# A four-layer megakernel on eight cores: the GpSimd product of scan states and C, with its two operands in the other order

## The chip, the cores and the metric

One Trainium2 chip, all 8 NeuronCores. Each core computes 4 of the 32 images and no core waits for another. The metric is the device time in microseconds (us) of the slowest core, the median of several executions.

## The reference

The input x is (32, 32, 56, 56) in float32. Four residual layers follow each other; `_gn` normalises each channel of each image over its 56 x 56 pixels.

```python
x = x + L0(gn(x))   # 3x3 conv to 4 ranks x 32 channels, mixed by a softmax over ranks
x = x + L1(gn(x))   # two Mamba branches over the 3136 tokens of an image
x = x + L2(gn(x))   # depthwise 5x5 convolution
x = x + L3(gn(x))   # recurrences of 9-tap conv1d down, up, right and left
...
def _mamba(...):    # per token t; d is one of 64 channels, n one of 16 states
    h  = exp(dt[d] * A[d, n]) * h + dt[d] * u[d] * B[n]
    ys = sum over n of h[d, n] * C[n]
    y  = ys + u * D_skip
```

The change concerns the product h[d, n] * C[n] of layer L1.

## The kernel before

**Layout.** Layer L1 is cut into chunks of T = 448 tokens of one image: 7 pieces of the sequence x 4 images = 28 chunks, j = 0 to 27. The two branches, 64 channels and 16 states make 2048 scans for a chunk. They are worked in 8 units of 128 partitions x DG = 2 blocks x 448 tokens, u = 0 to 7; gu = 8j + u counts the units, 224 in all. The 32 partitions of a quarter hold 32 channels of one state.

**One unit.** ScalarE writes the decays exp(dt A) into PSUM (`decay`, two ACTIVATE, L1058). The input dt u B goes into a slot of `DB`. It is made by VectorE for five units of a chunk (`times_b`, L1167, the row of B in PSUM and dt u in SBUF) and by GpSimd for the other three (`times_b` of `gpsimd`, L1250), for which ScalarE has first copied the row of B from PSUM to `BS` (L1030). VectorE runs the recurrence with TENSOR_TENSOR_SCAN (L1181) into `HS`. GpSimd then multiplies the states by C (`times_c`, L713) into one of four slots of `HC`. TensorE sums `HC` over the states (`add_states`, L875, two units at a time) into the bank Y.

**Shapes.** `HS` is [8 units, 2 blocks, 449]: 449 because the first column of a block carries the state put in; the product reads columns 1 to 448 of both blocks. A row of C is 448 long in `CS` and is read twice, once for each block, by an access pattern whose block step is zero (`unsqueeze(1).to_broadcast([P, DG, T])`). `HC` is contiguous, 896 long. In L1250 the row of B in `BS` is the first operand with such a pattern, dt u (blocks 896 apart in `DDB`) the second, and the output goes to blocks of `DB` 449 apart, from column 1. All operands are float32.

**GpSimd's queue.** In a chunk it runs, in an order written out by hand, 8 `times_c`, 3 `times_b`, 4 products or sums of 128 x 448 (`sp_rest` L1214, `log_full` L1221, `dt_sum` L1230, `dtu` L1237, which prepare dt and dt u of a later chunk) and 2 small copies of the carried state (`keep`, L1261). `log_full` at u = 7 waits for ScalarE's L985.

**TensorE's queue.** It is in order as well. At u = 0 it runs `add_states` of the last two units of the chunk before, and only then, at u = 1, `dt_proj` (L811), whose result ScalarE fetches (`dt_raw`, L959) before the decays of the units that follow. The spread of a row of B (`spread_b`, L861) uses one bank, which VectorE's L1167 or ScalarE's L1030 must have read before the next. In between lie pieces of the neighbouring layers (`between`): the norm and projection (L1386 to L1422) and, in two of every four chunks, the depthwise convolution (L1487).

**The last product** (gu = 223) is given to VectorE by the same function: `times_c(v, GU - 1, s_last)`.

Of the kernel before, what the change touches and what calls it, by code (L numbers as in the profile page):

```python
# [21 lines left out]
ALU = mybir.AluOpType  # L22
# [8 lines left out]
P = 128  # L31
# [387 lines left out]
T = 448  # L419
# [9 lines left out]
DG = DI // DB_  # L429
QUADS = BR * DG  # L430
UNITS_M = NG * BR
# [11 lines left out]
HALF_UNITS = UNITS_M // 2  # L443
C_SLOTS = 3
# [29 lines left out]
def scan_programs(nc, I, M, arena, early, bank, pairs, XH, XM, ksel, beta, s_xh, s_silu, s_om, s_ab, s_bc, between):  # L474
# [44 lines left out]
    HS = arena.cut(UNITS_M, DG, T1)  # L519
    HC = arena.cut(4, DG, T)  # L520
    DB = arena.cut(DB_SLOTS, DG, T1)
    DDB = arena.cut(2, QUADS, 2 * T).rearrange("p k q (a t) -> p k q a t", a=2)
    CS = arena.cut(C_SLOTS, HALF_UNITS, T)
# [153 lines left out]
    def ge(eng, sem, n):  # L677
        if n > 0:
            eng.wait_ge(sem, n)
# [24 lines left out]
    def times_c(eng, gu, signal):  # L704
        if gu < 0:
            return
        g = gu // HALF_UNITS
        eng.wait_ge(s_scan, gu + 1)
        if gu % HALF_UNITS == 0 or signal is s_last:
            eng.wait_ge(s_cld[g % C_SLOTS], C_LOAD * (g // C_SLOTS + 1))  # L710

        ge(eng, s_sum, (gu - 4) // 2 + 1)
        eng.tensor_tensor(HC[:, gu % 4, :, :], HS[:, gu % UNITS_M, :, 1:],  # L713
                          CS[:, g % C_SLOTS, gu % HALF_UNITS, :].unsqueeze(1).to_broadcast([P, DG, T]), ALU.mult).then_inc(signal, 1)

    def sync(sp):
        def load_xs(k):
# [407 lines left out]
    def vector(v):  # L1125
# [67 lines left out]
        for j in range(J):  # L1193
            for u in range(UNITS_M):
# [8 lines left out]
                if u == 7:  # L1203
                    silu_denominators(j + 3)

        times_c(v, GU - 1, s_last)
        gate(J - 1)

    def gpsimd(pool):
# [64 lines left out]
        for j in range(J):  # L1274
            for u in range(UNITS_M):
                times_c(pool, j * UNITS_M + u - 1, s_hc)
                if u == HALF_UNITS:
                    keep(j, 0)
                if u == 1:
                    keep(j - 1, 1)  # L1280
                if u == 5:
                    sp_rest(j + 2)
                if u == 7:
                    log_full(j + 2)
                    dt_sum(j + 2)
                if u in POOL_AT:
                    ahead, unit = POOL_AT[u]
                    times_b((j + ahead) * UNITS_M + unit)
                if u == 0 and j > 0:
                    dtu(j + 1)  # L1290
# [872 lines left out]
```

## Time and profile before

| what | value |
|---|---|
| median of 3 runs | 1138.11 us (1135.04 to 1139.5) |
| the profiled execution, its time | 1139.33 us |
| the profiled execution, span of its slowest cores (0 and 3) | 1137.5 us |
| spans of the 8 cores | 1128.1 to 1137.5 us |
| mean granted TensorE clock of the cores | 0.835 to 0.852 of full speed |
| busy in the span (core 3): PE, DVE, ACT, POOL | 860.4, 802.5, 772.6, 733.0 us |

The profile is of core 3. PE is TensorE, DVE VectorE, ACT ScalarE, POOL GpSimd, SP the queue that issues DMAs. Busy times are of instructions; waiting isn't counted. The time of the execution is 1.8 us above the span of its slowest core.

### The profile page before, as it was taken

The page shows a single profiled execution, that of the slowest core. Times are in us where ns is not written, and L with a number is a line of the kernel's source. Part 1 is how long each engine was busy: PE and PEld are TensorE (multiplying, and loading weights), DVE is VectorE, ACT ScalarE, POOL GpSimd, SP SyncE. Part 2 cuts the span into 40 slices and gives each one's busy share as a digit, 9 for nine tenths or more (in the row PEclk, how much of TensorE's full clock was granted, in tenths as well). Part 3 has the DMA queues.
Part 4 walks back from the last instruction along what each step waited for, and adds up shares of the span by engine and source line. Part 5 has one row for each costly group of instructions (what it writes and reads, how often), then busy time and mean ns, then how long its engine had stood idle before and what let it go on. Part 6 is the DMA issues. An engine that isn't in the chain of part 4 may idle for free. (4 is left out here: it accounts for less than half of the span.)

```text
span 1137.5 us, 19333 instructions; the slowest of 8 cores (1128.1 to 1137.5 us)
## 1 busy us (share of the span) xinstructions
PE 860.4 (76%) x6733; PEld 355.9 (31%) x6733; DVE 802.5 (71%) x914; ACT 772.6 (68%) x1766; POOL 733.0 (64%) x494
## 2 busy tenths in 40 slices
PE   0899657766668768777876787687667879999995
PEld 0444212211122112212211221222112347766773
DVE  4254159988998999999899989999988642222222
ACT  1156768878877887787788878877854268644276
POOL 4200049999999999999999999999997200000001
PEclk9989857868877788988887877888777989999998
DMA  6900178787788777888788777877772100000001
GB/s 144 187 1 1 35 173 173 171 177 161 174 178 175 175 168 165 174 178 173 156 174 183 174 166 173 174 172 168 169 162 51 24 1 2 3 3 2 3 2 58
DMA packets 45364, 136.60 MB, mean 120 GB/s; under 512 B 12792, under 2 KB 18802, under 8 KB 45010
## 3 DMA queue, kind: packets, MB, share of 16 engines
q1 hardware_dynamic: 45266, 135.36, 54.1%
q8 instruction: 53, 0.87, 0.3%
q14 instruction: 45, 0.37, 0.1%
HBM read 107.81 MB, written 16.11 MB: 109 GB/s over the span
## 5 line engine op out<-in xcount | busy, mean ns | idle before, releaser
L1181 DVE TENSOR_TENSOR_SCAN a_arena<-k_pair,a_arena 128x898 f32<-128x898 f32 x224 | 448.7, 2016 | 22.8 <-ACT k_pair L1058 16.7
L713 POOL TENSOR_TENSOR a_arena<-a_arena 128x896 f32<-128x896 f32 x223 | 428.5, 1934 | 15.9 <-PE k_bank L875 9.2
L1058 ACT ACTIVATE k_pair<-a_arena,a_a_neg 128x448 f32<-128x448 f32 x448 | 265.4, 626 | 11.8 <-DVE a_arena L1181 9.5
L861 PE MATMUL k_bank<-a_B,a_sel 96*128 96x448 bf16 x224 | 100.1, 447 | 165.0 <-ACT a_BS L1030 89.2
L1167 DVE TENSOR_TENSOR a_arena<-k_bank,a_arena 128x896 f32<-128x896 f32 x140 | 150.5, 1075 | 26.6 <-DMA a_arena<-dd_scratch 13.2
L1250 POOL TENSOR_TENSOR a_arena<-a_BS,a_arena 128x896 f32<-128x896 f32 x84 | 149.4, 1779 | 0.9 <-ACT a_BS L1030 0.9
L1806 POOL TENSOR_TENSOR d_OUT<-d_OUT,d_X3BC 128x896 f32<-128x896 f32 x3 | 6.3, 2085 | 220.9 <-ACT d_OUT L1940 220.9
L875 PE MATMUL k_bank<-a_arena,k_ksel 128*32 128x448 f32 x896 | 133.2, 677 | 10.4 <-POOL a_arena L713 8.7
L861 PEld LDWEIGHTS k_bank<-a_B,a_sel 96*128 96x128 bf16 x224 | 23.6, 105 | 302.1 <-ACT a_BS L1030 155.7
L247 PE MATMUL k_bank<-a_arena 96*128 96x448 f32 x168 | 70.8, 578 | 32.0 <-DMA a_arena<-a_arena 32.0
L1813 PE MATMUL k_bank<-d_warm 128*128 128x448 bf16 (+1 forms) x266 | 92.3, 376 | 0.0
L1487 PE MATMUL k_bank<-k_X,k_w_d 64*64 64x208 f32 (+7 forms) x414 | 86.5, 387 | 0.0
L312 ACT ACTIVATE k_X<-a_XH 32x112 f32<-32x112 f32 x112 | 45.3, 404 | 58.2 <-DVE a_XH L357 55.7
L2014 DVE TENSOR_TENSOR d_ROWS_T<-k_pair,d_ROWS_T 128x56 f32<-128x56 f32 x109 | 23.6, 217 | 77.3 <-PE k_pair L1864 77.3
L2014 DVE TENSOR_TENSOR d_COLS_T<-k_pair,d_COLS_T 128x56 f32<-128x56 f32 x109 | 23.6, 217 | 76.8 <-PE k_pair L1864 76.8
L1825 PE MATMUL k_pair<-d_BIASED,d_eye 128*64 128x56 f32 x872 | 63.4, 224 | 0.9 <-ACT d_BIASED L1913 0.9
L1864 PE MATMUL k_pair<-d_COLS_T,d_wr 128*64 128x52 f32 (+1 forms) x1308 | 60.9, 228 | 0.0
L1864 PE MATMUL k_pair<-d_ROWS_T,d_wr 128*64 128x52 f32 (+1 forms) x1308 | 60.9, 228 | 0.0
L811 PE MATMUL k_bank<-a_arena,a_w_dtp 128*128 128x448 f32 x56 | 51.3, 1020 | 6.3 <-DVE a_arena L1135 6.3
L352 DVE TENSOR_TENSOR a_arena<-k_bank,a_arena 128x448 f32<-128x448 f32 x28 | 17.4, 624 | 54.7 <-PE k_bank L247 54.7
L247 PEld LDWEIGHTS k_bank<-a_arena 96*128 96x128 f32 x168 | 33.2, 203 | 68.3 <-issue 62.9
L1487 PEld LDWEIGHTS k_bank<-k_X,k_w_d 64*64 64x64 f32 (+1 forms) x414 | 37.8, 156 | 53.3 <-issue 52.4
(196 smaller groups left out, 1464.6 us busy)
## 6 DMA issues: line engine op xcount, KB each, us to landing
a_arena<-c_scratch SPq DMA_DIRECT2D x224, 224.0 KB, 6.0
a_arena<-dd_scratch SPq DMA_DIRECT2D x108, 448.0 KB, 8.2
dd_scratch<-a_arena SPq DMA_DIRECT2D x28, 448.0 KB, 3.2
a_arena<-a_XH SPq DMA_DIRECT2D x112, 56.0 KB, 6.9
a_arena<-a_arena SPq DMA_DIRECT2D x12, 232.0 KB, 11.7
a_arena<-a_arena SPq DMA_DIRECT2D x12, 174.0 KB, 15.0
a_arena<-dd_scratch SPq DMA_DIRECT2D x8, 224.0 KB, 6.3
a_arena<-cw_scratch SPq DMA_DIRECT2D x4, 392.0 KB, 6.9
```

Source lines behind the costliest of these rows:

```text
L247: ins = nc.tensor.matmul(CV[u % 3][:, 0:CHW], wconv[:, kw, :], stv[:, i, c * ROWS:(c + 1) * ROWS, kw:kw + W], start=(kw == 0), stop=(kw == 2))
L713: eng.tensor_tensor(HC[:, gu % 4, :, :], HS[:, gu % UNITS_M, :, 1:], CS[:, g % C_SLOTS, gu % HALF_UNITS, :].unsqueeze(1).to_broadcast([P, ...
L861: nc.tensor.matmul(BK[:, 0:T], sel[:, u, :], B3[:, k % 2, :], start=True, stop=True).then_inc(s_bsp, 1)
L875: ins = nc.tensor.matmul(Y[C * q:C * (q + 1), 0:T], ssum[:, :], HC[:, gu % 4, q % DG, :], start=False, stop=(pair % NG == NG - 1))
L1058: ins = nc.scalar.activation(decays(gu, dg), DDB[:, k % 2, br * DG + dg, 0, :], ACT.Exp, scale=a_neg[:, a:a + 1])
L1167: nc.vector.tensor_tensor(DB[:, gu % DB_SLOTS, :, 1:], BK[:, 0:T].unsqueeze(1).to_broadcast([P, DG, T]), DDB[:, k % 2, br * DG:(br + 1) * ...
L1181: nc.vector.tensor_tensor_scan(h, pairs[gu % 2][:, DA_AT:DA_AT + DG * T1], b, 0.0, ALU.mult, ALU.add).then_inc(s_scan, 1)
L1250: nc.gpsimd.tensor_tensor(DB[:, gu % DB_SLOTS, :, 1:], row.unsqueeze(1).to_broadcast([P, DG, T]), DDB[:, k % 2, br * DG:(br + 1) * DG, 1, ...
L1487: ins = nc.tensor.matmul(to[:, :, w0 * B:w1 * B], w_d[src, t, dst], rhs[:, :, (w0 + band) * B:(w1 + band) * B], start=(n == 0), stop=(n == ...
L1813: nc.tensor.matmul(IDLE[:, 0:width], warm[:, 0:P], warm[:, 0:width], start=True, stop=True)
L1825: nc.tensor.matmul(CV[n % 2][m0:m0 + HALF_M, 0:STEP], eye[:, m0:m0 + HALF_M], BIASED[:, p % 2, at:at + STEP], start=True, stop=False)
L1864: ins = nc.tensor.matmul(CV[n % 2][m0:m0 + HALF_M, lo * B:hi * B], w, buf[:, at + (lo + band) * B:at + (hi + band) * B], start=False, stop ...
```

## The change

The two inputs of the product with C change places. Shapes, data, output, waits and the order of instructions stay. As the function is shared, the one call on VectorE changes too.

```diff
         ge(eng, s_sum, (gu - 4) // 2 + 1)
-        eng.tensor_tensor(HC[:, gu % 4, :, :], HS[:, gu % UNITS_M, :, 1:],
-                          CS[:, g % C_SLOTS, gu % HALF_UNITS, :].unsqueeze(1).to_broadcast([P, DG, T]), ALU.mult).then_inc(signal, 1)
+        eng.tensor_tensor(HC[:, gu % 4, :, :], CS[:, g % C_SLOTS, gu % HALF_UNITS, :].unsqueeze(1).to_broadcast([P, DG, T]),
+                          HS[:, gu % UNITS_M, :, 1:], ALU.mult).then_inc(signal, 1)
```

## Rows read from the trace of the kernel before

**Rows 1.** Busy time of each engine (and instructions) in three stretches of the span.

```profile
core 3: us, PE busy (x) PEld busy (x) DVE busy (x) ACT busy (x) POOL busy (x), PEclk, DMA share, GB/s
60.00:160.00 100.00, 80.65 (x245) 34.49 (x243) 34.01 (x87) 59.24 (x135) 8.76 (x9) 0.84 0.17 42
160.00:880.00 720.00, 519.42 (x2518) 154.13 (x2522) 668.21 (x510) 560.43 (x1247) 690.36 (x460) 0.80 0.76 167
880.00:1137.00 257.00, 232.32 (x3896) 154.38 (x3888) 79.76 (x288) 142.26 (x363) 14.42 (x7) 0.96 0.03 11
```

**Rows 2.** The same view cut by chunks: chunks 8 to 11 (core 3).

```profile
365.36:390.41 25.05, 18.39 (x82) 4.97 (x82) 24.03 (x19) 21.70 (x48) 25.02 (x17) 0.80 0.76 170
390.41:416.78 26.37, 16.93 (x82) 4.73 (x81) 25.55 (x24) 21.33 (x47) 26.21 (x20) 0.87 0.84 184
416.78:442.59 25.81, 20.48 (x104) 6.47 (x104) 23.56 (x18) 19.65 (x45) 23.90 (x16) 0.80 0.76 168
442.59:468.96 26.37, 21.24 (x105) 6.75 (x105) 23.73 (x18) 19.97 (x46) 25.08 (x18) 0.81 0.77 165
```

**Rows 3.** Groups by shape on POOL, whole span: count, busy us, mean ns, idle before.

```profile
L713 POOL TENSOR_TENSOR a_arena<-a_arena 128x896 f32<-128x896 f32 x223 | 428.5, 1934 | 15.9 <-PE k_bank L875 9.2 <-DVE a_arena L1181 6.7
L1250 POOL TENSOR_TENSOR a_arena<-a_BS,a_arena 128x896 f32<-128x896 f32 x84 | 149.4, 1779 | 0.9 <-ACT a_BS L1030 0.9
...
L1237 POOL TENSOR_TENSOR a_arena<-a_arena 128x448 f32<-128x448 f32 x28 | 31.8, 1135 | 0.2
...
L224 POOL TENSOR_TENSOR a_arena<-a_arena 128x3136 f32<-128x3136 f32 x1 | 6.8, 6782 | 0.2 <-DVE a_arena L384 0.2
...
L1806 POOL TENSOR_TENSOR d_OUT<-d_OUT,d_X3BC 128x896 f32<-128x896 f32 x3 | 6.3, 2085 | 220.9 <-ACT d_OUT L1940 220.9
...
L1462 POOL TENSOR_TENSOR k_w_d<-k_ksel,k_taps 128x1280 f32<-128x1280 f32 x1 | 2.3, 2340 | 20.7 <-DMA k_taps<-in_taps 20.7
```

**Rows 4.** Duration ns min/median/max of L713, then of L1250, on POOL.

```profile
L713 POOL TENSOR_TENSOR a_arena<-a_arena x223: 1913/1932/1973, 163.1 to 874.7; 128x896 f32<-128x896 f32 x112
L713 DVE TENSOR_TENSOR a_arena<-a_arena x1: 1093/1093/1093, 878.5 to 878.5; 128x896 f32<-128x896 f32 x1
...
L1250 POOL TENSOR_TENSOR a_arena<-a_BS,a_arena x84: 1762/1778/1804, 161.3 to 867.9; 128x896 f32<-128x896 f32 x84
```

**Rows 5.** POOL in order of time: start us, us.

```profile
398.32 1.93 POOL L713 TENSOR_TENSOR a_arena<-a_arena 128x896 f32<-128x896 f32 x1
400.21 1.80 POOL L1250 TENSOR_TENSOR a_arena<-a_BS,a_arena 128x896 f32<-128x896 f32 x1
401.95 3.83 POOL L713 TENSOR_TENSOR a_arena<-a_arena 128x896 f32<-128x896 f32 x2
```

**Rows 6.** Waits of POOL, chunks 10 and 11: us in total, times, longest.

```profile
POOL a_TEMPS L1221 <- ACT a_TEMPS L985: 1.6, 2, 0.8
POOL a_arena L713 <- PE k_bank L875: 1.5, 2, 1.1
```

**Rows 7.** Waits of VectorE from 160 to 880 us.

```profile
DVE a_arena L1181 <- ACT k_pair L1058: 16.7, 27, 2.9
DVE a_arena L1167 <- DMA a_arena<-dd_scratch: 13.2, 11, 2.6
DVE a_arena L1167 <- PE k_bank L861: 11.8, 15, 1.6
DVE a_arena L1181 <- issue: 5.7, 12, 0.6
```

**Rows 8.** All engines in order of time, chunk 15 (idle before, releaser in brackets).

```profile
562.36 0.54 ACT L1006 ACTIVATE a_B<-k_bank 32x448 bf16<-32x448 f32 x1 [1.65 <-PE k_bank L830]
...
567.86 1.09 DVE L1167 TENSOR_TENSOR a_arena<-k_bank,a_arena 128x896 f32<-128x896 f32 x1 [1.13 <-PE k_bank L861]
...
571.01 1.14 POOL L1221 TENSOR_TENSOR a_TEMPS<-a_TEMPS 128x448 f32<-128x448 f32 x1 [0.83 <-ACT a_TEMPS L985]
...
575.30 1.72 PE L875 MATMUL k_bank<-a_arena,k_ksel 128*32 128x448 f32 x8 [0.49 <-POOL a_arena L713]
```

**Rows 9.** Scans of VectorE: min/median/max ns, first and last start.

```profile
L1181 DVE TENSOR_TENSOR_SCAN a_arena<-k_pair,a_arena x224: 1997/2016/2028, 160.1 to 876.4; 128x898 f32<-128x898 f32 x112
```

## The prediction

> **What bounds the kernel now.** I read the busy time by stretch first. GpSimd's work with C lies wholly in the stage from 160 to 880 us; there GpSimd is busy 690.4 of 720 us (96%), VectorE 668.2 (93%), ScalarE 560.4 (78%), TensorE 519.4 (72%) [rows 1]. After 880 us GpSimd has seven instructions, so nothing of the change reaches that far but the moment at which the stage ends. The stage's pace is that of the scans: 224 of them start between 160.1 and 876.4 us [rows 9], 716.3 / 223 = 3.21 us each, 25.7 us a chunk.
>
> Then the same view cut by chunks, since a mean hides which engine sets the pace where. The chunks come in groups of four. In the first two (25.05 + 26.37 = 51.42 us) GpSimd is busy 25.02 + 26.21 = 51.23 us: it never rests. VectorE is busy 24.03 + 25.55 = 49.58 us there and has 1.8 us left. In the other two (25.81 + 26.37 = 52.18 us) GpSimd is busy 48.98 us and VectorE 47.29 us, and TensorE has its largest share, 41.7 us [rows 2]. The waits of GpSimd in these two add to 3.1 us, for ScalarE's L985 and for slots of `HC` that TensorE's L875 frees [rows 6]. So GpSimd bounds one half of the stage, and in the other half the pace comes from a ring through TensorE and ScalarE.
>
> The timeline of such a chunk shows the ring: ScalarE waits 1.65 us for TensorE at 562.36, VectorE 1.13 us for a spread row at 567.86, GpSimd 0.83 us for ScalarE at 571.01; from there three GpSimd instructions later TensorE's `add_states` waits 0.49 us for the product at 575.30 [rows 8], and behind it on TensorE stands `dt_proj`, on which ScalarE's next decays hang, and on them the scans. VectorE's idle time in the stage never names GpSimd: it is put down to the decays (16.7 us), the DMA of dt (13.2), the spread rows (11.8) and issue (5.7) [rows 7]. GpSimd acts on it only through TensorE's order and through `dtu`, which starts that DMA.
>
> **The change, step by step.**
>
> *Step 1, one product.* The trace has no product of these states with the row first. Two forms of 128 x 896 bracket the question. With the row second (L713) one takes 1934 ns; L1250, which also reads a repeated 448-long row and a two-block operand, but the row first, takes 1779 ns [rows 3]. The spreads are 1913 to 1973 and 1762 to 1804 ns, so the two don't overlap over 223 and 84 instructions, whatever ran beside them and whichever slot they used [rows 4]. The starts say the same: from 398.32 to 400.21 one L713 holds the engine 1.89 us, from 400.21 to 401.95 one L1250 holds it 1.74 us [rows 5]. The Trainium skill ("Perfetto Trace Analysis", GPSIMD Engine Instruction) asks for just that, spacing of starts rather than reported durations; the trace agrees within 0.01 us on the difference of 0.15.
>
> Is it the order that makes the 155 ns? Other differences stand beside it: L713 reads from column 1 of 449 and writes contiguously, L1250 reads blocks 896 apart and writes from column 1 of 449. A third pair of rows gives the price of no advantage at all: L1806, 896 elements without any repeated row, takes 2085 ns, and 448 contiguous elements take 1135 ns, a slope of (2085 - 1135) / 448 = 2.12 ns an element and 185 ns fixed. L224, which adds a repeated row as second operand in rows of 56, comes to (6782 - 185) / 3136 = 2.10, so there a repeated row in second place gained nothing. L1462, a repeated row first (and single values repeated second), comes to (2340 - 185) / 1280 = 1.68 [rows 3]. By the same measure L713 is 1.95 and L1250 1.78. The two forms with a repeated row first are the fastest two of this list. I take L1250's 1779 ns, so -155 ns. Bounds: L1462's rate gives 185 + 896 x 1.68 = 1690 ns (-244); the other side is L1806's 2085 ns (+151), if what L713 has over L1806 comes from the states standing first.
>
> The Trainium skill ("GPSIMD Engine Reference", Instruction dispatch) says that the two read streams share one SBUF port by turns, which sets a floor of about 2.5 cycles an element for two inputs. An estimate from it and the page's 1.2 GHz is 896 x 2.5 / 1.2 = 1867 ns. By that rule the order doesn't matter and the change gives nothing; L713's 1934 ns obeys it, L1250's 1779 ns lies below that floor. It is the second rival below, whose numbers come from rows.
>
> *Step 2, a chunk.* Eight products: 8 x 0.155 = 1.24 us less on GpSimd. Where it never rests, two chunks would shorten by 2.48 us if all else followed. VectorE has 1.8 us left in the same two chunks, so 1.8 is the cap; it also hands over with TensorE and ScalarE and won't close every gap. I take 1.1 us for the two. In the other two chunks GpSimd already rests 3.1 us, and on the ring between the wait for L985 and `add_states` lies one product: 0.155 us a chunk, 0.3 for the two. Together 1.4 us for four chunks.
>
> *Step 3, the stage.* 28 chunks are seven groups: 7 x 1.4 = 10 us. Lower bound with the faster product: only the ring's share, 7 x 0.3 = 2 us. Upper bound: VectorE's whole 1.8 us in the first two, and 1 us of the ring's slack (the dt DMA starts earlier by up to 1.2 us, against 13.2 us of waits [rows 7], 0.5 us a chunk) in the others: 7 x 2.8 = 20 us.
>
> *Step 4, the rest.* The one product on VectorE (1093 ns [rows 4]) is read from SBUF twice in either order; I cost it at nothing, and even a tenth of it is 0.1 us. DMAs, semaphores and the queues are those of before. The stages before 160 and after 880 us keep their length.
>
> Sum: the profiled execution, 1139.3 us, less 10 gives 1129; it stood 1.2 us above the median of the runs, so 1128 as a median.
>
> **Rivals.**
>
> *A. The product gets faster, but the stage doesn't follow.* Once GpSimd has slack, VectorE (49.6 of 51.4 us) and the ring set the pace, and less than 5 us comes of it: 1134 to 1138 us. For it: VectorE's small reserve, and that no wait of VectorE names GpSimd [rows 7]. Against it: 51.23 us of work in 51.42 us can't be another engine's pace.
>
> *B. The order changes nothing.* The 155 ns belong to the output pattern or the column offset of the states, which stay. L713 remains at 1934 ns, the time at 1138 us. For it: L713 is itself 151 ns faster than L1806 with the row in second place, so something other than "row first" matters [rows 3]. Against it: L1462.
>
> *C. It gets slower.* The states, read from an odd column, are a good first operand and a bad second one, and the product goes to L1806's 2085 ns: +0.151 x 8 = 1.21 us a chunk. The two chunks without rest take it in full, 2.4 us; the other two have 3.1 us of rest, but it stands at two fixed waits and hides perhaps 2 of the 2.4 us. 7 x (2.4 + 0.4) = 20 us: 1158 us. It decides for "slower" from about +45 ns a product (7 x 2 x 8 x 0.045 = 5 us). For it: only that L713's advantage over L1806 has no other named owner. Against it: L1250 reads a second operand of two blocks at full advantage.
>
> *D. All of GpSimd's gain reaches the end:* 28 x 1.24 = 35 us, 1103 us. VectorE's busy time forbids it in the first half of each group [rows 2].
>
> **How the numbers follow.** What a measurement of this kernel can tell from no change is about 0.5%, 5.7 us. Forecast (product at 1.69 to 1.82 us, and more than 5.7 us gained) 0.45; A 0.15; B 0.22; C 0.16; D 0.02. Faster: forecast and D, 0.47. Same: A, B and the mild end of C, 0.39. Slower: 0.14. The likeliest case alone spans 1118 to 1132 us, from the upper bound of 20 to a little over the 5.7 that sets it apart. The range for the whole takes in A and B, and the mild end of C: 1117 to 1143 us; what is left out is C's full price, D and a little above the upper bound, under 0.2 together.
>
> **What would show it.** Step 1: the group L713 on POOL at 1780 ns, with L1250, L1237 and L1806 unchanged. Rival B leaves it at 1934, C lifts it over 1980. Step 2: in the first two chunks of a group GpSimd gets idle time it didn't have, about 1.4 us in two chunks, and VectorE's idle time shrinks from 1.8 to about 0.7 us; TensorE's waits for L713 shrink. Step 3: scans start every 3.17 us in place of 3.21. If the product reads 1780 and the scans still start every 3.21 us, rival A holds. The forecast would be most wrong if the row's place had no effect of its own, or if a new wait for the spread rows takes VectorE's last reserve.

## The result, and the profile after

| kernel | median us | ratio to before (95%) |
|---|---|---|
| before, 12 runs | 1138.55 | |
| changed, 12 runs | 1135.25 | 0.9973 (0.9963 to 0.9984) |

The change takes 3.3 us, 0.27%, where 10 us were forecast. That is less than the 0.5% which the prediction called the bound of "faster", and it is real. The forecast time, 1128, is missed by 7 us; the time lies in the stated range.

The page after shows the group of the product with C where it was. Groups by shape on GpSimd, to be read beside [rows 3]:

```profile
L713 POOL TENSOR_TENSOR a_arena<-a_arena 128x896 f32<-128x896 f32 x223 | 428.2, 1932 | 15.2 <-PE k_bank L875 10.5 <-DVE a_arena L1181 2.4 <-DMA a_arena<-c_scratch 2.3
L1250 POOL TENSOR_TENSOR a_arena<-a_BS,a_arena 128x896 f32<-128x896 f32 x84 | 149.1, 1775 | 0.9 <-DMA a_arena<-dd_scratch 0.9
```

A mean of 1932 ns against 1934. Whoever stops here concludes that the order does nothing. The next view of the same line gives minimum, median and maximum, to be read beside [rows 4]:

```profile
L713 POOL TENSOR_TENSOR a_arena<-a_arena x223: 1758/2062/2112, 164.4 to 870.0; 128x896 f32<-128x896 f32 x112
L713 DVE TENSOR_TENSOR a_arena<-a_arena x1: 1093/1093/1093, 873.7 to 873.7; 128x896 f32<-128x896 f32 x1
```

Before, all 223 products lay between 1913 and 1973 ns. Now there are two levels. In order of time they alternate: on core 3 the even units (0, 2, 4, 6) take 2090 ns on average and the odd ones 1775, (2090 + 1775) / 2 = 1932.5. The change made every second product some 157 ns faster and the others as much slower. The timeline shows both beside each other, 2.10 us for an even unit (405.16), 1.78 for the odd one behind it (408.30):

```profile
405.16 2.10 POOL L713 TENSOR_TENSOR a_arena<-a_arena 128x896 f32<-128x896 f32 x1
407.21 1.14 POOL L1214 TENSOR_TENSOR a_TEMPS<-a_TEMPS 128x448 f32<-128x448 f32 x1
408.30 1.78 POOL L713 TENSOR_TENSOR a_arena<-a_arena 128x896 f32<-128x896 f32 x1
```

Cut by chunks, chunks 8 and 9 of the core shown last 24.88 and 26.42 us, GpSimd again without rest; against [rows 2] nothing has moved that a sum would show:

```profile
core 7: us, PE busy (x) PEld busy (x) DVE busy (x) ACT busy (x) POOL busy (x), PEclk, DMA share, GB/s
363.10:387.98 24.88, 18.79 (x82) 5.17 (x82) 24.03 (x19) 21.67 (x48) 24.86 (x17) 0.79 0.79 174
387.98:414.40 26.42, 18.04 (x81) 4.89 (x81) 25.57 (x24) 21.33 (x47) 26.26 (x19) 0.78 0.79 173
```

So two questions were open. What sets the two levels? And why does a change that leaves GpSimd's sum alone take 3 us?

### The profile page after: what moved, and what is told of

It is laid out like the page before. It is cut to its first block and busy times, and to the rows that moved or that the text cites. A ratio compares the mean times of both kernels' runs of the same rounds, so it can differ in the third digit from the quotient of the medians.

```text
span 1132.8 us, 19333 instructions; the slowest of 8 cores (1124.9 to 1132.8 us)
## 1 busy us (share of the span) xinstructions
PE 863.1 (76%) x6733; PEld 357.3 (32%) x6733; DVE 802.1 (71%) x914; ACT 772.0 (68%) x1766; POOL 732.4 (65%) x494
## 5 line engine op out<-in xcount | busy, mean ns | idle before, releaser
L713 POOL TENSOR_TENSOR a_arena<-a_arena 128x896 f32<-128x896 f32 x223 | 428.2, 1932 | 15.2 <-PE k_bank L875 10.5
L1058 ACT ACTIVATE k_pair<-a_arena,a_a_neg 128x448 f32<-128x448 f32 x448 | 265.1, 625 | 9.4 <-DVE a_arena L1181 9.1
L1250 POOL TENSOR_TENSOR a_arena<-a_BS,a_arena 128x896 f32<-128x896 f32 x84 | 149.1, 1775 | 0.9 <-DMA a_arena<-dd_scratch 0.9
L875 PE MATMUL k_bank<-a_arena,k_ksel 128*32 128x448 f32 x896 | 130.5, 664 | 18.1 <-POOL a_arena L713 15.6
L1864 PEld LDWEIGHTS k_pair<-d_COLS_T,d_wr 128*64 128x64 f32 x1308 | 46.9, 137 | 21.8 <-DVE d_COLS_T L2014 21.6
L1864 PEld LDWEIGHTS k_pair<-d_ROWS_T,d_wr 128*64 128x64 f32 x1308 | 46.9, 137 | 21.7 <-DVE d_ROWS_T L2014 21.7
```

The costliest lines, as they stand in the source:

```text
L713: eng.tensor_tensor(HC[:, gu % 4, :, :], CS[:, g % C_SLOTS, gu % HALF_UNITS, :].unsqueeze(1).to_broadcast([P, DG, T]), HS[:, gu % UNITS_M, ...
L875: ins = nc.tensor.matmul(Y[C * q:C * (q + 1), 0:T], ssum[:, :], HC[:, gu % 4, q % DG, :], start=False, stop=(pair % NG == NG - 1))
L1058: ins = nc.scalar.activation(decays(gu, dg), DDB[:, k % 2, br * DG + dg, 0, :], ACT.Exp, scale=a_neg[:, a:a + 1])
L1250: nc.gpsimd.tensor_tensor(DB[:, gu % DB_SLOTS, :, 1:], row.unsqueeze(1).to_broadcast([P, DG, T]), DDB[:, k % 2, br * DG:(br + 1) * DG, 1, ...
L1864: ins = nc.tensor.matmul(CV[n % 2][m0:m0 + HALF_M, lo * B:hi * B], w, buf[:, at + (lo + band) * B:at + (hi + band) * B], start=False, stop ...
```

## What sets the rate: experiments on addresses

**The theory.** States and C lie in one tile, the arena, so the distance between them doesn't depend on where it starts; bytes are counted from its start. A unit of states is 898 words of 4 bytes long and a block 449, so the two blocks that a product reads start at bytes 4 and 8 (modulo 16) in even units and at 12 and 0 in odd ones. A row of C always starts at 8. Take the distance from the first operand to the second, modulo 16, for the two blocks:

| kernel | even units | odd units |
|---|---|---|
| before (states, then C) | 4 and 0 | 12 and 8 |
| changed (C, then states) | 12 and 0 | 4 and 8 |
| L1250 (B at 0, then dt u at 8) | 8 and 8 | 8 and 8 |
| L1214, L1221, L1230, L1237 (448 long) | 0 | 0 |

The row of L1250 alone crosses from one tile to another (`BS` and the arena); it takes both to start at a multiple of 16, which no run here shows, though its 1779 ns fit.

If 4 and 8 are fast and 0 and 12 slow, every row of this table falls into place. Before, each product had one fast and one slow block, in even and in odd units alike, which is why nothing in [rows 4] betrayed the addresses. The swap turns the sign of each distance: 0 and 8 stay, 4 and 12 change places. I call this theory P. Its rivals, R in the expectations: the parity of the slot, or the second operand's own place (R2); and that the repeated row must come first.

**e1, C moved by 8 bytes.** Median 1141.2 us, ratio 1.0038 (1.0006 to 1.0069).

```diff
+    arena.cut(2)
     CS = arena.cut(C_SLOTS, HALF_UNITS, T)
+    arena.cut(2)
```

> The changed kernel with the rows of C moved on by 8 bytes in SBUF, nothing else. Theory P (the rate of a GpSimd product depends on how far the second operand starts behind the first, modulo 16 bytes: 4 or 8 is fast, 0 or 12 slow): the pattern of the changed kernel turns round, even units about 1775 ns and odd units about 2090. Rival R (the second operand's own column, or the parity of the unit's slot, sets the rate): even units stay at 2090, odd at 1775. Time, if the product of unit 7, alone on the ring from log_full to add_states, sets the pace: 0.31 us a chunk more than the changed kernel, 28 x 0.31 = 9 us at most, about 1139 to 1144 us; if only the mean of the products counts: 1135, as the changed kernel.

```profile
L715 POOL TENSOR_TENSOR a_arena<-a_arena x223: 1761/1810/2117, 173.6 to 888.6; 128x896 f32<-128x896 f32 x112
```

The line cannot say which units are which; in order of time the pattern has turned round, about 1775 ns in the even units and 2087 in the odd ones. (112 of the 223 products are of even units, so the median is the slowest of the fast ones here, and was the fastest of the slow ones before.) Neither parity nor the states' own place has changed, so both rivals fall.

**e2, two unused words behind each unit of states.**

```diff
-    HS = arena.cut(UNITS_M, DG, T1)
+    HS = arena.cut(UNITS_M, DG * T1 + 2)[:, :, 0:DG * T1].rearrange("p u (d t) -> p u d t", d=DG)
```

> The changed kernel with two unused words behind each unit of states, so that all units start at the same place modulo 16 bytes. Theory P: every product is slow, 2090 ns, distances 12 and 0. Rival R by slot parity: still 2090 and 1775. Time by the prediction's rival C: GpSimd has 1.2 us more a chunk than before, 1158 us; if the ring alone counts: 28 x 0.155 = 4 us over before, 1143.

**e3, e2's edit and e1's together.**

> The changed kernel with both, the two words behind each unit and C moved on by 8 bytes. Theory P: every product is fast, 1775 ns, distances 4 and 8. Rival R by the second operand's own column: all 2090. Time by steps 2 and 3 of the prediction (155 ns off each product): 1128 us, 2 to 20 us under before. If the ring alone counts, whose product is already fast in the changed kernel: 1134 to 1135.

**e4, the states first, as before, with e2's edit and C moved by 4 bytes.**

> The kernel before, states still first, with the two words behind each unit and C moved on by 4 bytes. Theory P: distances 8 and 4, every product 1775 ns with the order of before, and the time of e3. A theory by which the row must be first for the fast rate: 1932 ns or more.

Duration of L713 in e2, and of the same product, which an added line makes L715, in e3 and in e4 (minimum, median, maximum):

```profile
L713 POOL TENSOR_TENSOR a_arena<-a_arena x223: 2072/2092/2140, 163.7 to 891.5; 128x896 f32<-128x896 f32 x112
```

```profile
L715 POOL TENSOR_TENSOR a_arena<-a_arena x223: 1758/1771/1803, 162.1 to 864.0; 128x896 f32<-128x896 f32 x112
```

```profile
L715 POOL TENSOR_TENSOR a_arena<-a_arena x223: 1763/1774/1792, 161.7 to 866.0; 128x896 f32<-128x896 f32 x112
```

One level each: all slow in e2, all fast in e3, and all fast in e4, whose order is that of before. The order of the operands has no effect of its own; it was the sign of the distance. The times: e2 1157.79 us, 1.0193 (1.0157 to 1.0228); e3 1129.3 us, 0.9930 (0.9904 to 0.9956); e4 1131.07 us, 0.9930 (0.9897 to 0.9963).

**e11, the kernel before with e1's edit, a control.**

> The kernel before with the rows of C moved on by 8 bytes: a control. Theory P: each product still has one block at a fast distance and one at a slow one (12 and 8 in even units, 4 and 0 in odd ones), so 1932 ns uniformly, and 1138 us. A theory by which the place of C itself matters: other durations.

```profile
L715 POOL TENSOR_TENSOR a_arena<-a_arena x223: 1912/1927/1965, 163.7 to 871.5; 128x896 f32<-128x896 f32 x112
```

One level, 1928 ns on average, and 1137.69 us, 0.9992 (0.9957 to 1.0028): no effect of moving C by itself is seen.

**e7, the distance alone.** 35 extra products (the expectation says 46) on a tile of ones, in GpSimd's idle time.

```diff
+        for w in range(4):
+            tt(at(2, 0), at(0, w), at(1, w), ALU.mult).then_inc(s_g, 1)
...
+        for w in range(4):
+            tt(at(2, 0), at(0, w), at(1, w + 1), ALU.mult).then_inc(s_g, 1)
...
```

> The kernel before with 46 extra products on GpSimd on a tile of ones in its idle time ahead of the scans, 448 elements unless said. Second operand behind the first by 0, 4, 8, 12 bytes modulo 16, each at four places of the first. Theory P: 4 and 8 take about 980 ns, 0 and 12 about 1135, at every place; multiples of 16 bytes as 0; the place of the output adds nothing; 896 elements at 0 take 2085 and at 8 1780. Theory R2 (the second operand's own place counts): each group of four mixes both levels. A single value repeated: 970 ns, wherever it stands.

Distances 0 (L1283), 4 (L1286), 8 (L1289) and 12 bytes (L1292), each at four places of the first operand:

```profile
L1283 POOL TENSOR_TENSOR a_G<-a_G x4: 1129/1132/1144, 55.5 to 59.1; 128x448 f32<-128x448 f32 x4
```

```profile
L1286 POOL TENSOR_TENSOR a_G<-a_G x4: 972/978/979, 60.4 to 63.5; 128x448 f32<-128x448 f32 x4
```

```profile
L1289 POOL TENSOR_TENSOR a_G<-a_G x4: 973/976/976, 64.6 to 67.7; 128x448 f32<-128x448 f32 x4
```

```profile
L1292 POOL TENSOR_TENSOR a_G<-a_G x4: 1127/1128/1132, 68.8 to 72.4; 128x448 f32<-128x448 f32 x4
```

And, by groups: distances of 16, 32 and 64 bytes (L1295); the output at 4, 8, 12 with distance 0 (L1298) and with distance 8 (L1301); 896 elements at 0 (L1303) and at 8 (L1305); a single value repeated as second (L1308) and as first (L1311):

```profile
L1308 POOL TENSOR_TENSOR a_G<-a_G 128x448 f32<-128x448 f32 x4 | 4.1, 1028 | 0.3
...
L1311 POOL TENSOR_TENSOR a_G<-a_G 128x448 f32<-128x448 f32 x4 | 3.7, 932 | 0.3
L1295 POOL TENSOR_TENSOR a_G<-a_G 128x448 f32<-128x448 f32 x3 | 3.5, 1156 | 0.2
L1298 POOL TENSOR_TENSOR a_G<-a_G 128x448 f32<-128x448 f32 x3 | 3.4, 1140 | 0.2
L1301 POOL TENSOR_TENSOR a_G<-a_G 128x448 f32<-128x448 f32 x3 | 2.9, 982 | 0.2
...
L1303 POOL TENSOR_TENSOR a_G<-a_G 128x896 f32<-128x896 f32 x1 | 2.1, 2070 | 0.1
L1305 POOL TENSOR_TENSOR a_G<-a_G 128x896 f32<-128x896 f32 x1 | 1.8, 1793 | 0.1
```

For two full operands there are two levels, no third, and neither the output's place nor a multiple of 16 moves a product from one to the other (the mean of L1295 holds one product of 1206 ns, its median is 1132). (2070 + 1793) / 2 = 1931.5 ns, and the median product of before took 1932 [rows 4]. The extra work delays the first scan, so the run's 1154.15 us says nothing of the stage. The mean of L1308, 1028 ns, is no third level either. On this core one of its four products took 1259 ns, the others 932, 989 and 932. The long one doesn't go with the place of the value: it is the first of the four on cores 1 to 6, the second on core 0, and on core 7 none of them is long, but L1305 took 2100 ns there where the other seven cores have 1768 to 1797. On each core the long product is the one that starts while a cast on VectorE (L602, 96 x 1024) has some 0.5 us left. So L1308 without it is 932 to 990 ns. That the cast causes the delay of about 0.3 us is a reading of eight coincidences; no run moves it.

## Why the change takes 3 us: experiments on one unit

**e5, the row first in unit 7 alone.** 1133.51 us, 0.9959 (0.9948 to 0.9971).

```diff
+        states, c_row = HS[:, gu % UNITS_M, :, 1:], CS[...]...
+        first, second = (c_row, states) if gu % UNITS_M == UNITS_M - 1 else (states, c_row)
+        eng.tensor_tensor(HC[:, gu % 4, :, :], first, second, ALU.mult).then_inc(signal, 1)
```

> The kernel before with the row first in the product of unit 7 alone. All other products stay at 1932 ns, unit 7's falls to 1775 by the measured pattern. Ring theory (the product of unit 7 stands between log_full and add_states, and its length sets the pace): 28 x 0.155 = 4.3 us at most under before, so the whole gain of the change, 1134 to 1136 us. Theory that the change's gain is noise or comes from the two levels of all the units: 1138.

**e6, the row first in all but unit 7.** 1141.62 us, 1.0049 (1.0022 to 1.0076).

> The change on every unit but 7. Even units 2090 ns, units 1, 3, 5 1775, unit 7 1932: the mean rises by 20 ns. Ring theory: the gain is gone, 1138 to 1139 us. Theory that the pairing of slow and fast products as such helps: 1135 to 1136.

**e9, the row first in units 1, 3 and 5.** 1137.68 us, 0.9996 (0.9972 to 1.0020).

> The kernel before with the row first in the products of units 1, 3 and 5, which then take 1775 ns; unit 7 and the even units stay at 1932. GpSimd has 0.47 us less a chunk, nothing of it at unit 7. Two regimes (half of the chunks follow GpSimd's sum, the other half the ring with unit 7): 14 x 0.47 = 6.6 us under before at most, 1131 to 1134. If the product of unit 7 alone counts: 1138, no change.

**e10, the row first in all odd units.** 1131.02 us, 0.9936 (0.9914 to 0.9959).

> The row first in all odd units, states first in the even ones; no product is slower than before and four are 155 ns faster, by an edit of order alone. Two regimes: 14 x 0.62 + 14 x 0.155 = 10.9 us as the uncapped sum; e3 with twice as much off the products gained 8.6, so 1129 to 1131. Unit 7 alone: 1133.5 as e5.

One product of the eight, 28 x 0.157 = 4.4 us off it in the whole stage, gives as much as it is worth: e5 gains 4.4 us by the medians (3.3 to 5.9 by its interval). Three others, 0.47 us a chunk or 13 us in all, give nothing that the time shows (e9; 3.2 us at most by its interval). The timeline shows why. GpSimd and VectorE at the end of chunk 15, before, from where L1221 has waited 0.83 us for ScalarE at 571.01 [rows 8]:

```profile
572.22 1.14 POOL L1230 TENSOR_TENSOR a_arena<-a_TEMPS 128x448 f32<-128x448 f32 x1
573.32 1.93 POOL L713 TENSOR_TENSOR a_arena<-a_arena 128x896 f32<-128x896 f32 x1
...
575.21 1.77 POOL L1250 TENSOR_TENSOR a_arena<-a_BS,a_arena 128x896 f32<-128x896 f32 x1
...
577.07 2.03 DVE L1181 TENSOR_TENSOR_SCAN a_arena<-k_pair,a_arena 128x898 f32<-128x898 f32 x1 [0.49 <-issue]
```

and in the changed kernel:

```profile
567.96 1.14 POOL L1221 TENSOR_TENSOR a_TEMPS<-a_TEMPS 128x448 f32<-128x448 f32 x1 [0.41 <-ACT a_TEMPS L985]
...
569.17 1.14 POOL L1230 TENSOR_TENSOR a_arena<-a_TEMPS 128x448 f32<-128x448 f32 x1
570.27 1.77 POOL L713 TENSOR_TENSOR a_arena<-a_arena 128x896 f32<-128x896 f32 x1
...
572.01 1.77 POOL L1250 TENSOR_TENSOR a_arena<-a_BS,a_arena 128x896 f32<-128x896 f32 x1
...
573.86 2.03 DVE L1181 TENSOR_TENSOR_SCAN a_arena<-k_pair,a_arena 128x898 f32<-128x898 f32 x1 [0.34 <-issue]
```

The last two rows of each fence matter. L1250 here makes the input of unit 1. It ends at 575.21 + 1.77 = 576.98 before and at 573.78 after, and in both the scan of unit 1 starts 0.08 to 0.09 us later. The profile puts the wait down to "issue", so it never names GpSimd, but by the order of the program and these times it is a wait for GpSimd. The chain is log_full, dt_sum, the product of unit 7, the input of unit 1, scan; what shortens there by 0.15 us shortens VectorE's wait by as much, 0.49 to 0.34. What is saved on the products of units 1, 3 and 5 comes before `log_full`, and goes into GpSimd's waits for ScalarE and TensorE. The wait for ScalarE in e9, with the scan of unit 1 still held 0.49 us:

```profile
571.42 1.14 POOL L1222 TENSOR_TENSOR a_TEMPS<-a_TEMPS 128x448 f32<-128x448 f32 x1 [0.98 <-ACT a_TEMPS L986]
...
577.48 2.03 DVE L1182 TENSOR_TENSOR_SCAN a_arena<-k_pair,a_arena 128x898 f32<-128x898 f32 x1 [0.49 <-issue]
```

The wait grew from 0.83 to 0.98, and GpSimd's waits for TensorE in the stage from 9.2 to 19.6 us:

```profile
POOL a_arena L715 <- PE k_bank L876: 19.6, 17, 2.4
POOL a_TEMPS L1222 <- ACT a_TEMPS L986: 8.8, 9, 1.0
```

Made slower, the other products do count: e6 costs 3.7 us by the medians, 2.5 to 8.6 by its interval, where 0 to 1 were expected. In e2, where all eight are slow, VectorE's wait under "issue", 5.7 us before [rows 7], is the first of its list:

```profile
DVE a_arena L1181 <- issue: 33.4, 22, 3.0
```

So a product whose shortening gives next to nothing can still cost when it gets longer. The changed kernel is e5's edit and e6's at once: unit 7's gain, less what the slow even units cost. The two don't simply add: -4.4 and +3.7 us make -0.7 by the medians, and -3.3 was measured.

One chunk could mislead, so here is the same wait over all chunks and cores. The stage is the time from the first scan's start to the last's; the wait is VectorE's idle time before the scan of unit 1 that ends 0.09 us after the end of L1250's product for that unit; all are means of the eight cores of one execution.

| run | stage, us | wait for L1250, us a core | first two chunks of a group of four, us | other two, us |
|---|---|---|---|---|
| before | 714.1 | 16.4 | 51.17 | 51.53 |
| e11 (products as before) | 713.8 | 17.1 | 51.22 | 51.49 |
| changed | 712.0 | 15.3 | 51.07 | 51.29 |
| e5, unit 7 | 710.0 | 12.9 | 50.93 | 51.12 |
| e9, units 1, 3, 5 | 712.7 | 14.2 | 50.90 | 51.55 |
| e10, odd units | 707.7 | 10.4 | 50.59 | 51.17 |
| e6, all but unit 7 | 717.1 | 19.1 | 51.39 | 51.72 |
| e3, all fast | 704.3 | 7.3 | 50.28 | 50.97 |
| e2, all slow | 733.5 | 36.2 | 52.73 | 52.77 |

Wherever VectorE stood idle before the scan of unit 1, in all these traces, the scan started 0.09 us after L1250's end. Stage less wait is 696.7 to 698.5 us in every row: what these edits do to the stage, they do through this one wait. Before, it holds the scan of unit 1 in 21 of a core's 28 chunks, and for more than the 5.7 us under "issue", as part of it is put down to ScalarE's L1058. The table also corrects the picture of "one product only". Units 1, 3 and 5 do shorten the first two chunks of a group, where GpSimd hardly rests, by 0.2 to 0.3 us together; in the other two they give nothing. And unit 7 doesn't give 0.157 us in each chunk: it gives 0.2 us in the first two together and 0.4 in the other two. With both (e10) the time falls by 7.0 us by the medians (4.7 to 9.8 by its interval): the same swap, made in the odd units alone, is worth about twice what it is worth in all of them.

A rival is the clock: the mean granted TensorE clock of the eight cores was 0.845 before and 0.853 with the change. No run holds it fixed. In the stage itself, from 160 to 880 us, the profiled cores read 0.80 before [rows 1] and 0.79 after, so nothing there points to a faster clock as the cause of the shorter stage.

**e8 and e12, the rest of GpSimd's sums.** Moving one temporary and u by 8 bytes brings L1214, L1221, L1230 and L1237 from distance 0 to 8. In e8 on top of e3, in e12 on the kernel before.

```diff
+    arena.cut(2)
     U = arena.cut(U_SLOTS, T)
+    arena.cut(2)
...
-    XR, EE, VV, YG = (TEMPS[:, i, :] for i in range(4))
+    XR, EE, VV, YG = (TEMPS[:, i * T + at:(i + 1) * T + at] for i, at in enumerate((0, 0, 2, 4)))
```

> The kernel of e3 with the temporaries of softplus and u moved by 8 bytes too, so that L1214, L1221, L1230 and L1237 have their second operand 8 bytes behind the first. Theory P: 1135 ns becomes 980 for each. Ring theory: L1221 and L1230 stand on the ring in each chunk, 2 x 0.155 x 28 = 8.7 us under e3 at most, half of it likely, 1121 to 1126 us. If VectorE's reserve is used up: no more than 1 us under e3.

> The kernel before with only the temporaries of softplus and u moved by 8 bytes: L1214, L1221, L1230 and L1237 at 980 ns, the products with C at 1932. Four times 0.155 us less a chunk, two of them between the wait for L985 and add_states. Two regimes: 14 x 0.62 + 14 x 0.31 = 13 us uncapped, e8 gained 9.2 over e3: 1127 to 1131.

The groups in e8 (L1218, L1225, L1234 and L1241 there):

```profile
L1241 POOL TENSOR_TENSOR a_arena<-a_arena 128x448 f32<-128x448 f32 x28 | 27.4, 980 | 0.2
L1225 POOL TENSOR_TENSOR a_TEMPS<-a_TEMPS 128x448 f32<-128x448 f32 x28 | 27.4, 979 | 15.7 <-ACT a_TEMPS L989 15.6
L1234 POOL TENSOR_TENSOR a_arena<-a_TEMPS 128x448 f32<-128x448 f32 x28 | 27.4, 977 | 2.2
L1218 POOL TENSOR_TENSOR a_TEMPS<-a_TEMPS 128x448 f32<-128x448 f32 x28 | 27.3, 976 | 25.6 <-ACT a_TEMPS L983 25.6
```

e12: 1131.22 us, 0.9936 (0.9913 to 0.9959). e8: 1120.13 us, 0.9843 (0.9829 to 0.9857), 17.8 us under before and the best of all. It gained 9.2 us over e3, more than the 8.7 at most that were expected, and e12 alone gained 6.8. That L1221 and L1230, 2 x 0.155 x 28 = 8.7 us, give this gain and L1214 and L1237 none is argued from their place in the chain; no run moves two of the four without the others. Both gains are by the medians. The wait for L1250 is down to 9.0 us a core in e12 and 2.6 in e8. VectorE is then busy 672 of the 720 us from 160 to 880, and GpSimd 641.

```profile
160.00:880.00 720.00, 528.24 (x2600) 160.66 (x2601) 672.05 (x526) 562.69 (x1251) 641.37 (x461) 0.82 0.74 166
```

## Why the prediction was wrong, by its steps

*Step 1 failed.* "I take L1250's 1779 ns, so -155 ns": the mean moved by 2 ns, 1934 to 1932. The step gave the 155 ns between L713 and L1250 to the order. They belong to the distance between the operands' addresses, and the swap turned a uniform 1932 ns into 1775 and 2090. The step listed the other differences of the two forms and then chose by L1462, whose second operand is a single value repeated (932 to 990 ns in e7 at 448 elements, against 976 and 1132 for two full operands), another case altogether. It also took narrow durations over 223 units, "whichever slot they used", as a sign that the place doesn't matter. They were narrow because both parities averaged one fast and one slow block.

*The bounds of step 1 held almost.* 1690 to 2085 ns were to contain the product. The mean, 1932, lies between them, but the even units averaged 2090, just above, in a spread of 1758 to 2112. Both levels appeared, in one kernel.

*Steps 2 and 3 had about the right size, and missed the path.* Given a product of 1771 ns everywhere, they forecast 10 us (2 to 20), and e3 measured 8.6 (1137.85 to 1129.3). The split was 1.1 us in the first two chunks of a group and 0.3 in the other two; e3's table row, against before, has 0.9 and 0.6. What the steps lacked is the path: the gain doesn't come as GpSimd's sum but through the wait of unit 1's scan, in both halves. That the size came out near is in part luck, as too much in one half made up for too little in the other.

*The reading of the waits failed in one point.* "VectorE's idle time in the stage never names GpSimd", it "acts on it only through TensorE's order and through `dtu`". The direct wait, scan of unit 1 for L1250, was 16.4 us a core, hidden in the 5.7 us under "issue" and in a part of what was put down to the decays. The time at which another engine's instruction ended would have shown it.

*Rivals.* B was the nearest: its 155 ns did not belong to the order. But it forecast no change of any product and of the time, and the measured gain, 0.0016 to 0.0037, is clear of none. A's time, 1134 to 1138, was met by luck, as the product that A takes to be faster was not faster on average. C's mechanism, a product of 2085 ns, came true for four of eight units; for all eight it was priced at 1158 us, and e2 measured 1157.79. C would have decided had the pitch of the states been 900 words rather than 898.

*Chances.* 0.39 on "same" by the 0.5% bound, 0.47 on "faster"; same it was. The addresses had no chance of their own among the cases, though the numbers for them, 898, 449 and the start of the rows of C, stood in the program.

## What to carry to other kernels

When two instructions of one shape differ in time, write down the byte address of each operand before giving the difference to the order or the pattern, and look at minimum, median and maximum by unit after the change, since a mean can hide two levels that cancel. For float32 products and sums like these on GpSimd, place the second operand 4 or 8 bytes behind the first modulo 16: that took 14% off an instruction, and a few pads of two words with it 1.6% off this kernel (e8). Where an engine is busy for 99.6% of a stretch, its instructions still aren't worth their length each; ask which of them another engine waits for, and what stands ahead of that one.

## What the runs showed of the hardware

- GpSimd TENSOR_TENSOR, float32, 128 x 448 (e7): about 976 ns if the second operand starts 4 or 8 bytes behind the first modulo 16, about 1130 ns at 0 or 12; 128 x 896: 1793 ns at 8 and 2070 ns at 0. The slopes are (1793 - 976) / 448 = 1.82 and (2070 - 1132) / 448 = 2.09 ns an element, with L1283's median for distance 0.
- The slow slope is what the Trainium skill ("GPSIMD Engine Reference", Instruction dispatch) gives for two inputs: its 2.5 cycles at its 1.2 GHz are 2.08 ns, an estimate. The fast slope is 2.19 of these cycles, below that floor; the measurement decides.
- The output's place (L1298, L1301) changes the mean of either level by at most 8 ns. DVE's one product took 1093 ns in either order.
- In the traces of all fourteen runs a scan of unit 1 that GpSimd's L1250 held back started 0.09 us after that instruction's end.
